# Expert tile 1 of a mixture of experts: TensorE raises the counts of its up and down products once for four units in place of once per unit

**Trace summary.** The page is one execution under the profiler, slowest core; times in us unless marked ns, Lnnn a source line. Parts: engine busy times, 40 slices in busy tenths (PEclk is TensorE's granted clock), DMA queues, the critical chain, the costliest instruction groups (busy, mean ns, idle before and its releaser), DMA issues.

```text
span 711.9 us, 15645 instructions
## 1 busy us (share of the span) xinstructions
PE 680.5 (96%) x5748; PEld 557.4 (78%) x5748; DVE 543.2 (76%) x1218; ACT 413.8 (58%) x790; POOL 439.5 (62%) x465
## 2 busy tenths in 40 slices
PE   6899999999999988999999999999899899999998
PEld 3677878777877777999999999997457456666787
DVE  5787878787877876477777777764647999998676
ACT  3665666656665634476676676652336886665441
POOL 4748635556455423878998877836315699898130
PEclk9999999999999999999999999999999999999999
DMA  8301101011006564699989889885874610001000
GB/s 345 126 2 61 61 1 59 0 59 60 0 0 267 214 263 189 231 420 405 429 338 348 338 332 339 342 340 192 327 309 156 243 56 1 1 0 45 1 0 31
DMA packets 20365, 123.38 MB, mean 173 GB/s; under 512 B 2304, under 2 KB 6672, under 8 KB 13008
## 3 DMA queue, kind: packets, MB, share of 16 engines
q1 hardware_dynamic: 17376, 114.59, 41.9%
q0 software_dynamic: 2928, 8.00, 3.0%
HBM read 111.77 MB, written 10.81 MB: 172 GB/s over the span
## 4 chain that ended last, share of the span: by engine, by line
PE 80%; DVE 10%; ACT 5%; issue 3%; POOL 1%; DMA 1%; DVEq 0%; SPq 0%; ACTq 0%; PEldq 0%; POOLq 0%
PE banks L2248 68%; PE banks L2316 8%; DVE shown L2114 2%; PE banks L2884 2%; ACT probs L1120 1%; DVE negmax_raw L1637 1%; PE banks L2547 1%; ACT banks L1408 1%; DVE banks L2121 1%; DMA table<-in_table 1%; POOL rstd L697 1%; DVE stats L1517 0%; ACT turned_back L1419 0%; POOL q_heads_hi L709 0%; DVE xn L1529 0%
## 5 line engine op out<-in xcount | busy, mean ns | idle before, releaser
L2248 PE MATMUL banks<-xT,raw 128*128 128x128 f32 x992 | 150.4, 274 | 1.7 <-DVE xT L1902 1.7
L2248 PEld LDWEIGHTS banks<-xT,raw 128*128 128x128 f32 x992 | 133.6, 191 | 4.1 <-issue 2.4
L948 POOL TENSOR_TENSOR w_lo<-raw,w_hi 128x1024 fp32r<-128x1024 f32 x52 | 122.6, 2382 | 1.1 <-ACT w_hi L1240 0.5
L1271 ACT ACTIVATE banks<-banks,later 128x128 f32<-128x128 f32 x208 | 70.6, 340 | 58.2 <-PE banks L2248 56.9
L1908 DVE CAST mid_hi<-banks 128x128 fp32r<-128x128 f32 x208 | 60.1, 289 | 36.6 <-ACT banks L1271 34.5
L1150 ACT ACTIVATE probsT<-banks 128x512 f32<-128x512 f32 x68 | 40.1, 598 | 74.5 <-PE banks L2316 74.2
L1020 POOL TENSOR_TENSOR inject<-BCbc,drive 128x1024 f32<-128x1024 f32 x31 | 72.8, 2362 | 11.3 <-DVE shown L2114 6.4
L1637 DVE TENSOR_REDUCE negmax_raw<-banks 128x1 f32<-128x1024 f32 x64 | 77.5, 1211 | 0.5 <-PE banks L2248 0.5
L1120 ACT ACTIVATE probs<-banks,negmax 128x1024 f32<-128x1024 f32 x64 | 71.2, 1113 | 11.2 <-DVE negmax L1639 9.4
L2248 PE MATMUL banks<-w_hi,mid_hi 128*128 128x256 f32 x208 | 75.5, 363 | 0.0
L2316 PE MATMUL banks<-table,probs 128*128 128x128 f32 x512 | 69.6, 279 | 0.4 <-DVE probsT L1610 0.4
(11 more groups left out here) (360 smaller groups left out, 1749.7 us busy)
## 6 DMA issues: line engine op xcount, KB each, us to landing
raw<-in_w SPq DMA_DIRECT2D x31, 2048.0 KB, 9.7
ctx_raw<-in_ctxT SPq DMA_DIRECT2D x8, 1024.0 KB, 4.7
ctxT<-in_ctxT SPq DMA_DIRECT2D x4, 2048.0 KB, 8.7
ctxN<-in_ctxN SPq DMA_DIRECT2D x4, 2048.0 KB, 13.8
x_slots<-zero SPq DMA_DIRECT2D x1, 3968.0 KB, 12.5
y_slots<-y_tile POOLq DMA_DIRECT2D x29, 128.0 KB, 7.1
wf<-in_w SPq DMA_DIRECT2D x9, 384.0 KB, 5.9
BCbc<-bc_rows SPq DMA_DIRECT2D x6, 512.0 KB, 6.8
```

What stands on the lines that cost most here:

```text
L948: nc.gpsimd.tensor_tensor(w2_lo[i % WB][:, cols], raw[i % WB][:, EW // 2:][:, cols], w2_hi[i % 2][:, cols].bitcast(F32), ALU.subtract).the ...
L1271: nc.scalar.activation(to, held, ACT.Gelu, bias=b1[:, bass.ds(at + u, 1)]).then_inc(gelu_done, 1)
L2248: return nc.tensor.matmul(o, lhsT, rhs, start=start, stop=stop)
```

**Timings so far.**

| | before |
|---|---|
| median of 3 runs | 713.82 us (713.46 to 714.5) |
| the profiled execution | 713.69 us |
| its span | 711.9 us |
| TensorE matmul busy (PE) | 680.5 us, 96% |
| TensorE weight load busy (PEld) | 557.4 us, 78% |
| VectorE busy (DVE) | 543.2 us, 76% |
| ScalarE busy (ACT) | 413.8 us, 58% |
| GpSimd busy (POOL) | 439.5 us, 62% |
| share of PE in the chain that ended last | 80% |
| of that, the helper line of all matmuls (L2248) | 68% |

**Computes.**

```python
hidden = gelu(einsum('bld,efd->blef', x, w1) + b1, approximate=False)
exp_out = einsum('blef,edf->bled', hidden, w2) + b2
sel = take_along_axis(exp_out, topi[..., None], axis=2)
fused = sum(w[..., None] * sel, axis=2)
```

**Modification.** In tile 1 (units 8 to 15) the up product raises `up_done` only in every fourth unit (11 and 15), then by 4. The down product does the same with `down_done` from unit 4 on: it raises it by 4 in units 7, 11 and 15. Everywhere else each unit raises by 1 as before. The waits are not changed.

```diff
@@ -44,6 +44,7 @@
 PLAIN, SPLIT_AT, AHEAD = 3, (3, 5), 3
 HOT, REST_AT = 5, 4
+HAND = 4
@@ -2547,6 +2548,13 @@
+            def signal(ins, done, n, begin):
+
+                if not begin <= n < (PLAIN - 1) * UNITS:
+                    ins.then_inc(done, 1)
+                elif n % HAND == HAND - 1:
+                    ins.then_inc(done, HAND)
+
             def up(n):
@@ -2558,7 +2566,7 @@
                 for c in range(DC):
                     at = c * F0 + u * P
                     last = mm(up_bank(n)[:, 0:P], raw[i % WB][:, at:at + P], xT[i % 2][:, c, :], c == 0, c == DC - 1)
-                last.then_inc(up_done, 1)
+                signal(last, up_done, n, UNITS)
@@ -2585,7 +2593,7 @@
                 for k, (h, w) in enumerate(passes):
                     last = mm(o, h, w, u == 0 and k == 0, u == UNITS - 1 and k == len(passes) - 1)
-                last.then_inc(down_done, 1)
+                signal(last, down_done, n, HAND)
```

**Outcome.** About level: a run takes 0.25% more time than it did.

| | before | after |
|---|---|---|
| median of 22 runs | 713.43 us (712.73 to 714.5) | 715.26 us (714.56 to 716.26) |
| the profiled execution | 713.69 us | 714.52 us |
| its span | 711.9 us | 712.7 us |
| PE busy | 680.5 us | 680.2 us |
| ACT busy | 413.8 us | 412.9 us |

The ratio is 1.0025, with a 95% interval of 1.0019 to 1.0032, which is 1.4 to 2.3 us; 1.83 us is the difference of the medians. The forecast was 715.5 us, 714.7 to 716.2.

The account below looks back on a forecast made before the run. The prediction took TensorE to bound the kernel where the change acts. Stalls of 0.72 + 0.72 + 0.28 = 1.72 us on 713.82 us gave 713.82 + 1.7 = 715.5 us, range 714.7 to 716.2.

Parts of the forecast that it names:

- TensorE's stream of matmuls sets the time here: Tile 1: waits run through TensorE's matmuls unbroken for 32.74 us, so nearly all of an added wait reaches the end.
- The case on the other side: Raises left out save TensorE some hundredths each and a later wait absorbs part: 714.6 us, within 0.2%, chance 0.33.
- The two stalls at units 8 and 12: Weight load of down product 8 waits for its GELU, held until up product 11: 0.72 us; unit 12 as long again.
- The stall at unit 16: GELU 16 waits for a buffer freed with down product 15; load of down product 16 moves from 295.82 to 296.10, 0.28 us.
- the down count adds only that one stall: In the forecast's sum, the grouped down count costs TensorE time only at unit 16, 0.28 us.
- the raises left out are worth little: The change removes 15 raises of a count that nobody stands waiting for; worth little, with no term in the sum.
- slower by over 0.2%: Whole kernel: a time above 715.25 us, chance 0.62; the forecast of 715.5 us was called near that bound.
- the sum of 1.72 us: TensorE stalls at units 8, 12 and 16 added: 0.72 + 0.72 + 0.28 us, nearly all expected in the end time.

**Why the prediction was right.**

**The cause of the 1.83 us.** TensorE works the up products three units ahead of the down products. The change raises the up count once for four units, with the last of the four. When that raise comes, down product 8 is the next thing TensorE has to do, and GELU 8 has not begun. From the end of the last up product of the group (288.12) it takes a hand-over, a GELU and a hand-over, 0.45 us, until the weight load of down product 8 can start (288.57); without the wait that load starts some 0.28 us ahead of that end (0.55 us after the load of the up product, 287.29, so at 287.84). The stall is the sum, 0.73 us at unit 8, and the same at unit 12. At unit 16 the up count is raised one by one again, but the buffer of GELU 16 comes free only with down product 15 in place of 12, and TensorE, which has one up product to do in the meantime, stands for 0.35 us. The sum of the three is 1.81 us, and the tile stretch of the mixture (from the first up product to the last y_tile) grew from 216.54 to 218.34 us. That groups of two, which fit into the lead, cost nothing is shown by a run with both counts grouped so: 216.56 us for the same stretch, and a whole time of 0.9994 of before, with 1 inside its interval.

**That TensorE's stream of matmuls sets the time here: right.** The chain was unbroken in tile 1 before. Of the 1.81 us of the three stalls, 1.80 reached y_tile. With the up count grouped in tile 0 as well, two more stalls of 0.73 and 0.72 us came, and the stretch grew by 1.41 us more. From y_tile to the end it stayed at 219.0 us in the changed kernel and was 219.2 us with tile 0 grouped too. The case on the other side, that a later wait for a load or a buffer takes up part of the shift, didn't come but for some 0.04 us in that run.

**The two stalls at units 8 and 12, forecast at 0.72 us each: right.** They measured 0.73. The forecast came from four numbers of the rows: the start of a GELU 0.04 us behind the up product's end, a GELU of 0.37 us, a hand-over of 0.04 us back to TensorE, and the 0.27 us by which the load had started ahead of the up product's end. That the other three GELUs of a group would take 0.37 us each was too much (0.26 us), which changes nothing. With the up count alone grouped, these two stalls and no other stood in the trace (0.73 and 0.72 us, stretch +1.44 us).

**The stall at unit 16, forecast at 0.28 us: right in kind, 0.07 us too small.** It measured 0.35. The step that was short is the hand-over from the down product to ScalarE. It was set at 0.04 us behind the modelled end of the down product's row, as for an up product, but here it took 0.09: the row ends at 295.55 + 0.60 = 296.15 and the GELU starts at 296.24. The chain that ended last shows where the 0.05 went, at unit 12, which waits for the up count, and at unit 16, which waits for the down count:

```profile
292.37 0.02 issue
292.39 0.38 ACT mid L1272
...
296.16 0.02 issue
296.18 0.02 ACTq L1271
296.19 0.04 issue
296.24 0.38 ACT mid L1272
```

L1271 is the wait for the down count, which stands in the kernel behind the wait for the up count. It is an instruction of its own on ScalarE's queue (ACTq), and where it is the one that ends the wait, it and an issue of 0.04 us come in front of the GELU (296.18 to 296.24). With the down count alone grouped, the chain has the same at units 8 and 12 (288.48 and 292.33, then issues of 0.05 us). The shape of the matmul is not the cause: the y_tile copy, which also waits for a down product, started 0.04 us behind the modelled end of one before the change (491.80 + 1.03 = 492.83, then 492.87). What is left of the 0.07 is a GELU of 0.38 in place of 0.37 us and rounding. The Trainium skill, "Perfetto Trace Analysis", in its section "Tensor Engine Instruction (MATMUL, LD_WEIGHTS)", says that the profiler estimates this end from the instruction's size. How far it lies from the true end no run here shows.

**That the down count adds only that one stall: right for the sum, but only because the up count hides the others.** Grouped alone, the down count stalled TensorE at units 8, 12 and 16, by 0.34, 0.34 and 0.35 us (stretch +1.03 us). GELU 8 then waits for down product 7, where it had waited for 4, and GELU 12 for 11 in place of 8. In the whole change GELU 8 waits for up product 11 too (and GELU 12 for 15), which comes later, and a stall is set by the later of two waits and not by their sum. The prediction didn't look at the down count in these two units, so that its sum holds there is luck.

**That the raises left out are worth little: right, and nothing that a trace resolves.** Groups of two leave out 11 raises and cause no stall, and the stretch differed by 0.02 us. In the changed kernel's own rows, units that raise no count follow one another at 0.88 us (289.11 to 289.99 to 290.87 for the up products), the same as units that raised both before. The Trainium skill, "TensorE: Matmul & The Clock Gate", section "The cost: per-tile semaphore tail", gives 26.3 ns for each increment at the end of a series of small tiles. If that held for these 15 raises the change would have saved about 0.39 us, as an estimate from that page. These runs don't show it: the stalls (1.81 us) and the growth of the stretch (1.80 us) leave 0.01 us for it. Here each raise has 0.44 us of matmuls around it, and the spacing doesn't change without it.

**The range.** 715.26 us is inside 714.7 to 716.2, and slower by over 0.2%, the case given 0.62, is what came, though closely: 1.83 us against a bound of 1.43, and the lower end of the interval, 0.19%, lies just under that bound. The forecast took the kernel before at 713.82 us, the median of three runs, and 22 runs gave 713.43. On that, the sum of 1.72 us gives 715.15, so the forecast shift was 0.11 us short while the time was forecast 0.2 us too long. That the medians differ by 1.83 us and the stalls sum up to 1.81 is closer than runs that lie up to 1.1 us from their median can be trusted to be.

**What to carry to other kernels.**

A producer may put several units under one raise of a count only as far as it runs ahead of the point where it needs the consumer's answer: with a lead of three units, groups of two were free and groups of four of the up count cost 0.73 us each: the consumer's whole turn and the head start that the next weight load had. Groups of three were not run. Look at both directions, since a grouped count that returns buffers stalls in the same way (0.35 us for each group here), and where both stand in front of the same instruction the later one sets the stall. Fewer raises were worth nothing on a TensorE that is busy throughout, so there was nothing to win against that risk.

**What the runs showed of the hardware that was not expected.**

- GELUs of 128x128 that wait behind one another overlap: four took 1.14 us in the changed kernel and two took 0.63 us with groups of two, where one alone takes 0.37, so each further one adds 0.26 us. ScalarE had caught up before TensorE needed the second of a group.
- After a stall the first pair of down matmuls takes longer. The next up product starts 0.54 us after it (288.57 to 289.11) in place of 0.44 us (289.55 to 289.99). In an unbroken stream the weight load begins 0.11 us ahead of its matmuls (288.79 and 288.90 before the change); after the stall both start at 288.57. That 0.10 us is part of the 0.73, and the idle time on the matmul's row, 0.46 us, leaves it out.
- ScalarE's wait for the down count, the second count in front of a GELU, is an instruction of its own on its queue (0.02 us, ACTq L1271). Where that wait ends last, the GELU starts 0.09 us behind the matmul's row (296.15 and 296.24) in place of 0.04.
- The start of the mixture scattered between 275.15 and 276.33 us over the six traces, one of each kernel, more than some of the effects in question.
